# Product keys: the right half's cut made by ScalarE and GpSimd instead of VectorE and GpSimd

## The diff under test

ScalarE computes, for each head, `relu(LIFT * (threshold - sum))` of the right sums, with the scaled threshold as bias. GpSimd subtracts this scaled shortfall where it multiplied by a comparison before, so that sums below the threshold become large negative numbers; the spread copies apply a relu, which makes them zero. VectorE keeps only the left comparison. GpSimd makes both splits before the two cuts.

```diff
                 for u in range(4):
                     rows = slice(K * u, K * u + K)
-                    A.copy(blocks[rows, :, u, :], right_t[rows, :, :]).then_inc(blocks_made, 1)
+                    A.activation(blocks[rows, :, u, :], right_t[rows, :, :], ACT.Relu).then_inc(blocks_made, 1)
+
+            def shortfall(b):
+                act.wait_ge(best_made, b + 1)
+                A.activation(lifted[:, :], best[:, :, 7], ACT.Copy, scale=LIFT).then_inc(lifted_made, 1)
+                act.wait_ge(lifted_made, b + 1)
+                act.wait_ge(sums_made, 2 * b + 1)
+                for h in range(H):
+                    ins = A.activation(kept[:, 1, h, :], factors[:, 1, h, 0:2 * K], ACT.Relu, scale=-LIFT,
+                                       bias=lifted[:, h:h + 1])
+                ins.then_inc(shortfall_made, 1)
...
             for i in ROUNDS:
                 if exists(i + 1):
                     store_half(i + 1)
+                if exists(i):
+                    shortfall(i)
...
-                for n, side in enumerate((1, 0)):
+                for side in (1, 0):
                     hot = factors[:, side, :, 2 * K * side:2 * K * side + K]
                     second = factors[:, side, :, 2 * K * side + K:2 * K * side + 2 * K]
                     TT(second, second, hot, ALU.subtract).then_inc(split_made, 1)
-                    value = factors[:, side, :, 2 * K * (1 - side):2 * K * (1 - side) + 2 * K]
-                    pool.wait_ge(kept_made, 2 * b + n + 1)
-                    TT(value, value, kept[:, side, :, :], ALU.mult).then_inc(cut_made, 1)
+                right_value, left_value = factors[:, 1, :, 0:2 * K], factors[:, 0, :, 2 * K:4 * K]
+                pool.wait_ge(shortfall_made, b + 1)
+                TT(right_value, right_value, kept[:, 1, :, :], ALU.subtract).then_inc(cut_made, 1)
+                pool.wait_ge(kept_made, b + 1)
+                TT(left_value, left_value, kept[:, 0, :, :], ALU.mult).then_inc(cut_made, 1)
...
             def compare(b):
-                for n, side in enumerate((1, 0)):
-                    dve.wait_ge(sums_made, 2 * b + n + 1)
-                    value = factors[:, side, :, 2 * K * (1 - side):2 * K * (1 - side) + 2 * K]
-                    V.tensor_tensor(kept[:, side, :, :], value, best[:, :, 7:8].broadcast_to([P, H, 2 * K]), ALU.is_ge) \
-                        .then_inc(kept_made, 1)
+                dve.wait_ge(sums_made, 2 * b + 2)
+                V.tensor_tensor(kept[:, 0, :, :], factors[:, 0, :, 2 * K:4 * K], best[:, :, 7:8].broadcast_to([P, H, 2 * K]),
+                                ALU.is_ge).then_inc(kept_made, 1)
```

More of the change, by code:

```diff
@@ L2501, in product_keys @@
     ON_POOL = (1, 2)
-    FAR = 1.0e30
+    FAR, LIFT = 1.0e30, 2.0 ** 64
     x, xnT, identity = m["x"], m["xnT"], m["identity"]
@@ L2530, in product_keys @@
         out_t, kept = carve([GB, S]), carve([2, H, 2 * K])
-        given_sb = carve([8, 4, K])
+        given_sb, lifted = carve([8, 4, K]), carve([H])
         sim_ps = [ps(f"sim_ps{r}", [P, H, 2, K]) for r in range(2)]
@@ L2543, in product_keys @@
         given_stored, weighted_pool, dve_step = sem("given_stored"), sem("weighted_pool"), sem("dve_step")
+        lifted_made, shortfall_made = sem("lifted_made"), sem("shortfall_made")
         row_stats = RowStats(nc, m, new_semaphore, tag)
```

## What the kernel has to compute

```python
q = (xn @ w_q.T).reshape(b, t, H, 2, DK)
sim1 = jnp.einsum('bthd,hkd->bthk', q[..., 0, :], keys[:, :, 0, :])
sim2 = jnp.einsum('bthd,hkd->bthk', q[..., 1, :], keys[:, :, 1, :])
s1, i1 = jax.lax.top_k(sim1, K)
s2, i2 = jax.lax.top_k(sim2, K)
all_sc = (s1[..., :, None] + s2[..., None, :]).reshape(b, t, H, K * K)
fs, pk = jax.lax.top_k(all_sc, K)          # K = 8 experts of each head
fi = jnp.take_along_axis(all_idx, pk, axis=-1)
hidden = jax.nn.gelu(jnp.einsum('btd,bthkd->bthk', xn, expert_down[fi]), approximate=False)
hidden = hidden * jax.nn.relu(fs)
return jnp.einsum('bthk,bthkd->btd', hidden, expert_up[fi])
```

## Where the time went without the edit

| what | value |
|---|---|
| median of three runs | 1154.96 us |
| span of the profiled execution | 1158.8 us |
| busy, share of the span | PE 83%, VectorE 64%, ScalarE 50%, GpSimd 36% |
| product-key rounds in steady state | about 842 to 1005 us |
| idle of VectorE's groups in that stretch | 4.4 us, the sum of its rows |
| gelu of a bank, ScalarE, 128x512 | 601 ns, two in a round |
| copy of the second half's scores, ScalarE, 128x256 | 372 ns |

### Its profile

How to read it: one execution, slowest core, us unless ns; L and a number is a source line. 1 busy time by engine, 2 the same in 40 slices (tenths; PEclk the granted TensorE clock), 3 DMA queues, 4 the chain that set the end, 5 groups by cost and what they waited for, 6 DMA issues and landing times. The chain is left out here.

```text
span 1158.8 us, 27007 instructions
## 1 busy us (share of the span) xinstructions
PE 961.0 (83%) x10973; PEld 638.6 (55%) x10973; DVE 738.0 (64%) x2034; ACT 583.3 (50%) x956; POOL 414.1 (36%) x426
## 2 busy tenths in 40 slices
PE   4999898999989997998797692887766676689997
PEld 2677533443333444777576392555555565557776
DVE  3588677547665373653476133379899999646764
ACT  3365465535555434653563560576545655325442
POOL 4330300000000011776101656246678778723341
PEclk9799999999999997998899896988778888799999
DMA  7000000000000008000000221200000000000001
GB/s 274 1 3 3 19 1 1 0 1 0 1 0 1 1 0 302 3 3 3 2 3 2 79 79 48 73 1 1 1 3 3 2 3 3 2 2 2 3 2 37
DMA packets 15433, 27.95 MB, mean 24 GB/s; under 512 B 1104, under 2 KB 13264, under 8 KB 14544
## 3 DMA queue, kind: packets, MB, share of 16 engines
q1 hardware_dynamic: 14288, 24.14, 5.8%
q0 software_dynamic: 1024, 2.10, 0.6%
HBM read 20.33 MB, written 5.90 MB: 23 GB/s over the span
## 5 line engine op out<-in xcount | busy, mean ns | idle before, releaser
L1341 PE MATMUL l0f_ctl<-l1f_in,l0f_in 128*128 128x512 f32 x320 | 145.5, 598 | 0.0
L133 POOL TENSOR_SCALAR row_var_eps<-row_mean_var 128x12 f32<-128x12 f32 (+2 forms) x16 | 3.8, 237 | 352.0 <-DVE row_mean_var L128 351.2
L563 DVE TENSOR_REDUCE l_neg_max<-l_ring 128x4 f32<-128x512 f32 x128 | 82.1, 683 | 62.6 <-PE l_ring L424 62.1
L522 ACT ACTIVATE l_probs<-l_scores 128x1024 f32<-128x1024 f32 x64 | 65.6, 1025 | 82.2 <-PE l_scores L432 82.2
L2712 ACT COPY l2f_blocks_sb<-l2f_right_t_sb 32x1024 f32<-32x1024 f32 x64 | 66.8, 1044 | 66.7 <-PE l2f_given_ps L2637 34.9
L1341 PEld LDWEIGHTS l0f_ctl<-l1f_in,l0f_in 128*128 128x128 f32 x320 | 61.4, 192 | 70.6 <-issue 69.1
L2637 PE MATMUL l2f_given_ps<-l2f_blocks_sb,l2f_left_t_sb 128*32 128x128 f32 x1024 | 47.9, 364 | 32.0 <-ACT l1f_in L2718 20.3
L713 POOL TENSOR_TENSOR l_squares<-l_exps 128x1024 f32<-128x1024 f32 x32 | 60.6, 1894 | 29.8 <-ACT l_exps L969 29.8
L1061 DVE TENSOR_REDUCE l_neg_max<-l_scores 128x8 f32<-128x1024 f32 x32 | 39.2, 1225 | 44.8 <-PE l_scores L765 44.8
L2637 PEld LDWEIGHTS l2f_given_ps<-l2f_blocks_sb,l2f_left_t_sb 128*32 128x32 f32 x1024 | 42.1, 148 | 44.1 <-issue 43.9
L382 POOL TENSOR_SCALAR_AFFINE_SELECT l_probs<-l_probs 128x1024 f32<-128x1024 f32 x32 | 35.0, 1092 | 61.6 <-ACT l_probs L522 61.6
(11 more groups left out here) (470 smaller groups left out, 2652.2 us busy)
## 6 DMA issues: line engine op xcount, KB each, us to landing
l1f_in<-in_l1f SPq DMA_DIRECT2D x1, 4580.0 KB, 13.5
l0f_in<-in_l0f SPq DMA_DIRECT2D x1, 2302.5 KB, 8.0
l0f_in<-in_l2f SPq DMA_DIRECT2D x1, 2080.5 KB, 18.7
l1f_in<-in_l2u SPq DMA_DIRECT2D x1, 2048.0 KB, 8.2
sorted_rows<-first_in SPq DMA_DIRECT2D x1, 1856.0 KB, 12.0
l1f_sorted<-sorted_rows SPq DMA_DIRECT2D x7, 256.0 KB, 4.8
expert_rows<-l1f_sorted SPq DMA_DIRECT2D x7, 256.0 KB, 2.2
x_in<-in_x SPq DMA_DIRECT2D x1, 1024.0 KB, 4.9
```

The lines of the kernel that those rows point to most:

```text
L522: nc.scalar.activation(probs[c % 2][:, 2 * pair:2 * pair + 2], scores2[:, :, :, :, :], ACT.Exp, scale=SCORE_SCALE).then_inc(exp_done, 1)
L563: ring.free(V.tensor_reduce(out, score_bank(b, half, g), AX.X, ALU.max, negate=True), ("score", b, half, g))
L1341: return nc.tensor.matmul(out, lhs, rhs, start=start, stop=stop)
```

## Expected

The prediction took VectorE to set the pace, with ScalarE's in-order queue costing more than the removed comparison gains: a net loss of 1 to 3 us in each four rounds, some 6 in all, giving 1161 us, between 1150 and 1173.

## On the chip

Change in run time: +0.95%.

The changed kernel took 1169.65 us (median of four runs, 1167.31 to 1172.41) against 1155.06 us for the kernel before: a ratio of 1.0095, 95% interval 1.0050 to 1.0139. So the change makes the kernel slower, by 10 to 15 us.

What follows compares the result with a forecast made beforehand.

Steps and rivals of the forecast that it cites:

- VectorE as the limit: Product-key rounds: the vector engine sets the pace, idle 4.4 us of 163 from 842 to 1005 us; rounds take 10 to 11.6.
- The comparison is worth 1.0 us a round, about 0.6 after the wait for the second sum: VectorE, 16 rounds: one comparison less saves 1.0 us each; 0.3 to 0.6 us gained in rounds with its own weighting.
- The right half is ready about 4 us after the threshold: Right half through ScalarE, then GpSimd's 1.3 to 1.7 us subtraction: transposition 0.3 to 0.8 us later without a VectorE weighting.
- The eight activations at 0.25 us each, 2.3 us with the copy: ScalarE, right half: eight 128x64 bias activations behind one another at 0.25 us each, 2.3 us with the scaled copy.
- The loop in rounds with a store becomes 11 to 13 us: Rounds weighted on GpSimd: store, matmuls, spread, half's copy, two gelus and new 2.3 us take 11 to 13 us, against 10 to 10.4.
- Two rounds in four lose 1 to 2 us and two gain 0.4, so 1 to 3 us in each four and some 6 in all: Product-key rounds: two in four lose 1 to 2 us each, two gain about 0.4; net loss some 6 us in all.

## Afterwards

### Why the prediction was right in direction and short in size

**The main cause.** ScalarE works strictly in its program order, and the change put 2.3 us of activations, behind a wait for the threshold, ahead of the gelus, of the store of the products (in the seven rounds that prepare GpSimd's weighting) and of the spread. With those activations in place but read by nobody, and the comparison still taken off VectorE, the layer took 213.3 us; without them it took 203.1, less than the 207.3 of the kernel before. That is 10.2 us for the queue, 4.2 of it in the first round. Part of it is the comparison's gain, lost again: put into the kernel before, the same activations made the layer only 3.9 us longer. When GpSimd also waits for the activations, as in the changed kernel, the layer takes 220.8 us: another 7.5 us, because a shortfall that ScalarE starts late makes VectorE late too.

**VectorE as the limit: right.** It was busy for 97.9 us of 100 in the rounds. But other limits stood right behind it, as the next step shows.

**The comparison is worth 1.0 us a round, about 0.6 after the wait for the second sum: too much.** With the comparison gone and nothing in its place the layer fell from 207.3 to 203.1 us, 0.26 us a round, and the kernel by 0.47%. From 842 to 1002 us of that kernel VectorE's comparisons took 15.8 us, against 27.9 from 842 to 1005 us before: 0.86 us less in each of 14 rounds, as the one left went from 1034 to 1126 ns. The wait for the second sum was 0.45 us a round where 0.3 was forecast. A part of the rest is GpSimd's new order, which the prediction left out: with both splits ahead of the right cut, that cut ends 3.39 us after the threshold, against 3.15, so in rounds without a weighting on VectorE the transposition starts 3.48 us after the threshold, against 3.53 before. Rounds with a store are of this kind, and they gained nothing (20.6 to 20.7 us for two, against 20.4 to 20.6). In three of the seven, ScalarE's store, TensorE's matmuls and ScalarE's spread were the limit besides, in a loop of 9.8 to 10.5 us.

**The right half is ready about 4 us after the threshold: right where ScalarE is free, wrong otherwise.** In the changed kernel, the round whose threshold ended at 1006.82 us had its copy start at 1006.86 and its right transposition 3.74 us after the threshold; that is a round without a weighting on VectorE, in which the kernel before needed 3.24 to 3.58, once 4.04. In rounds with VectorE's own weighting it was 4.21 against 4.65, a gain of 0.4. But in nine of 16 rounds ScalarE was still spreading the batch before; there the copy started 0.6 to 4.1 us late and the transposition 4.3 to 7.8 us after the threshold. The prediction took the path as always starting at the threshold; it starts when ScalarE's queue gets there.

**The eight activations at 0.25 us each, 2.3 us with the copy: right.** They took 334 ns each and started 0.24 us apart; from the copy's start to their end 2.26 us. The Trainium skill, ScalarE: Activation LUTs, section "What ACT_TABLE_LOAD costs", gives 280 ns + 0.833 ns an element for an activation with a pointer bias, by which an estimate for 64 elements is 333 ns, and an overlap of 93 ns between activations behind one another: the trace agrees, with 334 ns and starts 0.24 us apart. The same page of the Trainium skill, section "Table sets: the hidden batching unit", has relu and copy in every table set; the trace agrees, with the layer's single table load, 1.28 us, as before. A spread by relu took 1055 ns, one by copy 1044.

**The loop in rounds with a store becomes 11 to 13 us: right.** It took 12.4 to 12.75 in six of seven such rounds, 11.6 in the last. It came out at the slow end of the range. Its matmuls waited 3.9 to 8.8 us for the store and then ran in 3.64 us at a granted clock of 0.50 (the 1.2 GHz level), two of seven in 3.3 to 3.4 us at 0.55 to 0.57. Two stretches, one before and one after:

```profile
920.40:922.30 1.90, 1.90 (x72) 1.90 (x76) 1.90 (x12) 0.00 (x0) 1.90 (x3) 1.00 0.03 9
```

```profile
916.60:920.20 3.60, 3.60 (x69) 3.60 (x73) 3.60 (x3) 0.00 (x0) 3.60 (x3) 0.50 0.02 5
```

Before, two of seven such products ran in 1.95 us at a granted clock of 1.00 (the 2.4 GHz level); there TensorE had been idle for 2.1 and 3.3 us. Another ran in 3.64 us after the same 3.3 us of idle, so how much of the slower clock follows from the longer waits is not shown. All seven products together took 21.3 us before and 24.9 after.

**Two rounds in four lose 1 to 2 us and two gain 0.4, so 1 to 3 us in each four and some 6 in all: mis-sized.** Two rounds with a store took 25.5 and 25.3 us in place of 20.6 and 20.4, 2.4 us lost in each; the two others gained 0.5 to 1.0 us each. Three groups of four rounds took 49.9, 48.0 and 46.7 us against 46.0, 45.1 and 43.2: 3.9, 2.9 and 3.5 us lost. From the first to the last spread the layer lost 11.8 us. The forecast's own 1 to 3 us in each four makes 4 to 12 in all, and its 6 lies in the lower half of that.

**The first round: not foreseen.** ScalarE's eight gelus that open the layer now stand behind the first threshold; the first spread starts 22.6 us after the layer's opening, against 18.2. So the layer's 13.5 us are, rounded, 4.4 in the first round and 11.8 in the rounds behind it, less 2.6 at its end, where TensorE happened to have the higher clock (1.00 against 0.74); the forecast had 6 for the rounds and nothing for the other two. The measured 1169.65 us lies inside the stated range of 1150 to 1173, 8.65 us above the forecast of 1161.

**Open.** The timed ratios carry an uncertainty of about 0.4%, and each kernel has one profile, so differences of a few microseconds between two layers may be those of two executions. What taking the comparison away gives with GpSimd's old order was not tried. That putting the store ahead of the shortfall shortens the layer by 3.5 us is seen in one profile and not in the times. And with all weighting on VectorE the changed kernel's time is 7.6 us above that of the kernel before with the same weighting, where its layer is 1.6 us longer. So the share of the stores in the loss rests on the profiles alone.

### What to carry to other kernels

Work moved to an engine with idle time costs what it delays in that engine's queue, not its duration against the idle share: look for the loop through other engines that the queue closes in each round, here store, matmuls, spread, and add the new work to that loop. Before giving work away from the busiest engine, ask what that engine would wait for next; here the second sum (0.45 us a round), GpSimd's later cut and, in some rounds, the loop stood within half a microsecond, so the gain was small whatever took the work over. And a wait placed early in a queue also counts in the first round, where the engine would otherwise have started on work that depends on nothing.

### What the runs showed that was not expected

When nobody waits for the result of the added activations, their delay on ScalarE is largely made good in the round behind the two with a store: with them put into the kernel before, rounds took 12.7, 12.7 and then 8.3 us. When GpSimd, and through it VectorE, waits for them, as in the changed kernel, it is not: 12.7, 12.5 and then 10.5 us.

GpSimd's cut of 128x512 took 1270 ns after the change, and 1501 ns on average before, where one of the two started beside a comparison on VectorE and took 1.72 us. VectorE's remaining comparison, which now runs beside GpSimd's two splits, went from 1034 to 1126 ns.
